# Early loads reordered, and the quantized weight units and FFN groups of tile 0 started two steps sooner in a two-layer sequence kernel

**Profile.** The page is one execution under the profiler, slowest core; times in us unless marked ns, Lnnn a source line. Parts: engine busy times, 40 slices in busy tenths (PEclk is TensorE's granted clock), DMA queues, the critical chain, the costliest instruction groups (busy, mean ns, idle before and its releaser), DMA issues.

```text
span 1266.2 us, 15184 instructions; the slowest of 8 cores (1249.7 to 1266.2 us)
## 1 busy us (share of the span) xinstructions
PE 1057.2 (83%) x4501; PEld 440.9 (35%) x4592; DVE 872.3 (69%) x1268; ACT 590.9 (47%) x890; POOL 179.5 (14%) x131
## 2 busy tenths in 40 slices
PE   3756998358869898799989999998999998966866
PEld 0212333013323333334434444443444443422322
DVE  5477766978657668729785429796428794279985
ACT  3543646454876185444345424345525246142543
POOL 1090003602274332300000000000000000000000
PEclk8878989588979898899999999999999999998998
DMA  7996595686625865785996554352445344211621
GB/s 146 237 208 190 156 246 182 216 254 220 224 89 180 247 200 182 250 223 184 208 227 223 192 184 175 138 180 98 166 173 202 142 150 151 82 59 51 224 100 67
DMA packets 45999, 222.30 MB, mean 176 GB/s; under 512 B 4576, under 2 KB 6752, under 8 KB 32992
## 3 DMA queue, kind: packets, MB, share of 16 engines
q1 hardware_dynamic: 39376, 195.12, 45.8%
q0 software_dynamic: 6544, 26.22, 11.2%
HBM read 202.44 MB, written 38.80 MB: 191 GB/s over the span
## 4 chain that ended last, share of the span: by engine, by line
PE 50%; DVE 19%; DMA 13%; issue 11%; ACT 6%; DVEq 1%; POOL 1%; SPq 0%; ACTq 0%; POOLq 0%
PE PS L499 15%; PE PS L483 14%; DMA MB<-WQ 6%; PE PS L527 3%; PE PS L434 3%; DMA QB<-WQ 3%; PE PS L555 3%; PE PS L596 3%; PE PS L410 3%; PE PS L415 2%; DVE ALF L973 2%; ACT SQQ L1213 2%; DVE FP L884 1%; PE PS L396 1%; DMA WHB<-WH 1%
## 5 line engine op out<-in xcount | busy, mean ns | idle before, releaser
L483 PE MATMUL PS<-XF,FP 128*128 128x512 bf16 x1003 | 234.4, 389 | 15.1 <-DVE X L900 6.3
L499 PE MATMUL PS<-HM,FP 128*128 128x512 bf16 x1005 | 231.5, 385 | 1.9 <-DVE X L900 0.6
L483 PEld LDWEIGHTS PS<-XF,FP 128*128 128x128 bf16 x1024 | 99.9, 100 | 143.7 <-issue 33.7
L499 PEld LDWEIGHTS PS<-HM,FP 128*128 128x128 bf16 x1024 | 100.3, 99 | 125.4 <-issue 9.6
L884 DVE SCALAR_TENSOR_TENSOR FP<-QB,PS 128x512 bf16<-128x512 f32 x128 | 81.5, 682 | 73.5 <-POOL QB L1490 36.7
L1295 ACT ACTIVATE HM<-PS,SM,QS 128x512 bf16<-128x512 f32 x128 | 96.4, 776 | 74.7 <-PE PS L483 74.4
L392 PE MATMUL PS<-SQC,ONES 128*128 128x512 bf16 x115 | 50.9, 443 | 74.2 <-ACT SQQ L1213 63.4
L900 DVE SCALAR_TENSOR_TENSOR X<-PS,QS,X 128x512 f32<-128x512 f32 x64 | 47.4, 747 | 92.0 <-PE PS L499 91.8
L1490 POOL TENSOR_SCALAR QB<-QB,QS 128x1024 f32<-128x1024 f32 x64 | 75.8, 1187 | 174.2 <-DMA QB<-WQ 173.4
L852 DVE TENSOR_REDUCE MX<-MB 128x1 f32<-128x1024 f32 x64 | 75.2, 1208 | 33.9 <-DMA MB<-WQ 33.7
L1194 ACT ACT_TABLE_LOAD x70 | 89.8, 1283 | 4.7 <-DMA SM<-SMI 3.4
(11 more groups left out here) (134 smaller groups left out, 1635.0 us busy)
## 6 DMA issues: line engine op xcount, KB each, us to landing
FP<-QD SPq DMA_DIRECT2D x48, 1024.0 KB, 5.9
MB<-WQ SPq DMA_DIRECT2D x64, 512.0 KB, 6.3
QB<-WQ SPq DMA_DIRECT2D x64, 512.0 KB, 5.9
LW<-KVRD SPq DMA_DIRECT2D x24, 768.0 KB, 5.3
QD<-FP SPq DMA_DIRECT2D x16, 1024.0 KB, 6.0
X<-XT SPq DMA_DIRECT2D x8, 1024.0 KB, 10.1
LW<-WCD SPq DMA_DIRECT2D x8, 1024.0 KB, 5.0
LW<-KVR POOLq DMA_DIRECT2D x8, 768.0 KB, 11.7
```

The lines of the kernel that those rows point to most:

```text
L483: ins = te.matmul(b, w[:, kk, fs], XF[:, kk, :], start=(kk == 0), stop=(kk == KT - 1))
L499: ins = te.matmul(b, w[:, kk, os_], HM[:, kk, :], start=(kk == 0), stop=(kk == 15))
```

**Timings so far.**

| What | Value |
|---|---|
| median of 3 runs | 1268.96 us |
| the profiled execution's own time | 1267.26 us |
| span of its slowest core | 1266.2 us |
| spans of the 8 cores | 1249.7 to 1266.2 us |
| busy PE / DVE / ACT / POOL | 1057.2 / 872.3 / 590.9 / 179.5 us |
| mean granted TensorE clock, slowest core | 0.933 |
| chain that ended last: PE / DVE / DMA / issue | 50% / 19% / 13% / 11% |
| data moved | 222.30 MB, 176 GB/s |

**Computes.**

```python
def reference(x, ...):                       # x: (8, 2048, 1024)
    # layer 0
    y = layernorm(x)
    x = x + (layernorm(minGRU(y, Wz, Wh)) * gamma + beta + y)   # gates, exact scan over time
    x = x + qat_ffn(layernorm(x))
    # layer 1
    x = x + rwkv(layernorm(x), Wk, Wv, Wr, Wo)                  # time mix, scan over time, Wo
    y = layernorm(x)
    return x + tanh(y @ weight @ aux_weight1 @ aux_weight2 + bias)

def fake_quant_weight(w):                    # one scale for a whole matrix
    scale = max(abs(w)) / 127
    return clip(round(w / scale), -128, 127) * scale

def qat_ffn(h):                              # W_fc: 4096 x 1024, W_proj: 1024 x 4096
    h = h @ fake_quant_weight(W_fc).T + b_fc + 2 * (h @ A_fc.T) @ B_fc.T
    h = gelu(h)
    return h @ fake_quant_weight(W_proj).T + b_proj + 2 * (h @ A_proj.T) @ B_proj.T
```

**Change tried.** The tables are rewritten: tile 1 quantizes 12 units instead of 8 and starts them at step 6 instead of 8; the FFN groups start at step 10 of tile 1 instead of 12; the folding products end at step 4 instead of 6. By the tables, 8 groups instead of 4 are done at the end of tile 1, 24 instead of 22 at the end of tile 2 and 44 instead of 40 after step 10 of tile 3, so the tail holds 4 `pr` groups instead of 8. The first loads for the maximum go ahead of tile 1's input, tile 2's input is loaded at step 8 of tile 0 instead of 12, and tile 1's first norm is one step later. Three of the casting loads wait for tile 1's input as well; the gate weights' loads wait for only half of tile 0's input.

```diff
-LN1_AT = {0: {1: range(0, 4), 2: range(4, 8)}, ...
-ROW1_AT = {0: 3, 1: 5, 2: 7}
-NORM1_AT = {0: {4: (0,), 5: (1,), 6: (2,), 7: (3,)}, ...
+LN1_AT = {0: {2: range(0, 4), 3: range(4, 8)}, ...
+ROW1_AT = {0: 4, 1: 5, 2: 7}
+NORM1_AT = {0: {5: (0,), 6: (1,), 7: (2,), 8: (3,)}, ...
-COMP = {0: (0, 0, 0, 0, 0, 0, 0, 2, 3, 3, 3, 3, 2, 2), 1: (2, 2, 2, 2, 2, 2, 2, 0, 0, 0, 0, 0, 0, 0)}
-FILL = {0: (0, 1, 1, 2, 2, 2, 2, 2, 3, 2, 2, 2, 2, 1), 1: (3, 3, 3, 2, 2, 2, 3, 2, 3, 2, 2, 3, 2, 2),
-        2: (2, 2, 2, 0, 0, 0, 0, 0, 0, 0, 0, 0, 0, 0)}
-QUANT = {1: (0, 0, 0, 0, 0, 0, 0, 0, 1, 1, 1, 1, 2, 2), 2: (1, 1, 1, 2, 2, 2, 2, 2, 2, 2, 2, 2, 2, 2),
-         3: (2, 2, 2, 2, 2, 2, 2, 2, 3, 2, 3, 2, 3, 2)}
-FFCAP = {1: (0,) * 12 + (2, 2), 2: (1,) * 8 + (3,) * 6, 3: (1, 2) * 4 + (3,) * 6}
+COMP = {0: (0, 0, 0, 0, 0, 0, 0, 2, 3, 4, 4, 4, 3, 2), 1: (2, 2, 2, 2, 2, 0, 0, 0, 0, 0, 0, 0, 0, 0)}
+FILL = {0: (0, 1, 1, 2, 2, 2, 2, 2, 3, 2, 2, 2, 2, 1), 1: (3, 3, 3, 3, 2, 2, 3, 2, 3, 2, 2, 3, 2, 3),
+        2: (2, 2, 0, 0, 0, 0, 0, 0, 0, 0, 0, 0, 0, 0)}
+QUANT = {1: (0, 0, 0, 0, 0, 0, 1, 1, 1, 1, 2, 2, 2, 2), 2: (1, 1, 1, 1, 2, 2, 2, 2, 2, 2, 2, 2, 2, 2),
+         3: (2, 2, 2, 2, 2, 2, 2, 2, 2, 2, 0, 2, 2, 2)}
+FFCAP = {1: (0,) * 10 + (2, 2, 2, 2), 2: (1,) * 8 + (2, 2, 1, 1, 1, 1), 3: (2,) * 8 + (2, 0, 2, 0, 0, 2)}
...
-Q_EARLY = 28
+Q_EARLY = 32
...
@@ the tail, TensorE @@
             for n in units:
-                lora(n)
-                if n > 57:
-                    pr(0, 1, n - 58)
+                if n not in quant_at[NT - 1, 11][:soon]:
+                    lora(n)
+                if n in (61, 62):
+                    pr(0, 1, n - 57)
...
@@ the tail, VectorE @@
+        for hf, num in late:
+            pr_add(0, hf, num)
         quant(56)
         quant(57)
...
@@ POOL's list @@
-        gw.wait_ge(*XIN[0, 1].at())
+        gw.wait_ge(*XIN[0, 0].at())
...
                     gw.wait_ge(*RED.at(nfill - 1))
+                    gw.wait_ge(*XIN[1, 1].at())
                     cast(A1D, A1b[:], A1T)
...
@@ the list of loads @@
         yw.wait_ge(*WHD[0].at())
+        max_load(0)
+        max_load(1)
         x_half(1, 0)
         x_half(1, 1)
-        for c in range(4):
-            max_load(c)
+        max_load(2)
+        max_load(3)
...
-                if (t, s) == (0, 12):
+                if (t, s) == (0, 8):
                     x_half(2, 0)
                     x_half(2, 1)
-                if (t, s) == (1, 8):
+                if (t, s) == (1, 6):
                     yw.wait_ge(*CE.at(31))
...
-                if (t, s) == (1, 5):
+                if (t, s) == (1, 4):
                     quant_load(0)
```

More of the change, by code:

```diff
@@ L29 @@
 HALF = (slice(0, 4), slice(4, 8))
-LN1_AT = {0: {1: range(0, 4), 2: range(4, 8)}, 1: {3: range(0, 4), 4: range(4, 8)}, 2: {5: range(0, 4), 6: range(4, 8)}}
-ROW1_AT = {0: 3, 1: 5, 2: 7}
-NORM1_AT = {0: {4: (0,), 5: (1,), 6: (2,), 7: (3,)}, 1: {6: (0,), 7: (1,), 8: (2,), 9: (3,)}, 2: {7: (0,), 8: (1,), 9: (2,), 10: (3,)}}
+LN1_AT = {0: {2: range(0, 4), 3: range(4, 8)}, 1: {3: range(0, 4), 4: range(4, 8)}, 2: {5: range(0, 4), 6: range(4, 8)}}
+ROW1_AT = {0: 4, 1: 5, 2: 7}
+NORM1_AT = {0: {5: (0,), 6: (1,), 7: (2,), 8: (3,)}, 1: {6: (0,), 7: (1,), 8: (2,), 9: (3,)}, 2: {7: (0,), 8: (1,), 9: (2,), 10: (3,)}}
 HS_LATE = {6: range(0, 4), 7: range(4, 7)}
 HS_SOON = {3: range(0, 2), 4: range(2, 4), 5: range(4, 5), 6: range(5, 6), 7: range(6, 7)}
-HS_AT = {0: HS_SOON, 1: HS_LATE, 2: {7: range(0, 7)}, 3: HS_SOON}
-COMP = {0: (0, 0, 0, 0, 0, 0, 0, 2, 3, 3, 3, 3, 2, 2), 1: (2, 2, 2, 2, 2, 2, 2, 0, 0, 0, 0, 0, 0, 0)}
-FILL = {0: (0, 1, 1, 2, 2, 2, 2, 2, 3, 2, 2, 2, 2, 1), 1: (3, 3, 3, 2, 2, 2, 3, 2, 3, 2, 2, 3, 2, 2),
-        2: (2, 2, 2, 0, 0, 0, 0, 0, 0, 0, 0, 0, 0, 0)}
-QUANT = {1: (0, 0, 0, 0, 0, 0, 0, 0, 1, 1, 1, 1, 2, 2), 2: (1, 1, 1, 2, 2, 2, 2, 2, 2, 2, 2, 2, 2, 2),
-         3: (2, 2, 2, 2, 2, 2, 2, 2, 3, 2, 3, 2, 3, 2)}
-FFCAP = {1: (0,) * 12 + (2, 2), 2: (1,) * 8 + (3,) * 6, 3: (1, 2) * 4 + (3,) * 6}
+HS_AT = {0: {4: range(0, 3), 5: range(3, 5), 6: range(5, 6), 7: range(6, 7)}, 1: HS_LATE, 2: HS_SOON, 3: HS_SOON}
+COMP = {0: (0, 0, 0, 0, 0, 0, 0, 2, 3, 4, 4, 4, 3, 2), 1: (2, 2, 2, 2, 2, 0, 0, 0, 0, 0, 0, 0, 0, 0)}
[4 more added lines that the diff above has]
+FFCAP = {1: (0,) * 10 + (2, 2, 2, 2), 2: (1,) * 8 + (2, 2, 1, 1, 1, 1), 3: (2,) * 8 + (2, 0, 2, 0, 0, 2)}
 POST_Q, POST_F = 2, 3
@@ L95, in quant_buf, with in_ring @@
     return n % 2 if n < Q_EARLY else (n - Q_EARLY) % 4
-Q_EARLY = 28
+Q_EARLY = 32
 Q_FOUR = (8, 16)
-PAIR_ORDER = [("l", 0), ("l", 1), ("h", 0), ("x", 0), ("l", 2), ("h", 1), ("x", 1), ("l", 3), ("h", 2), ("x", 2),
+PAIR_ORDER = [("l", 0), ("l", 1), ("h", 0), ("x", 0), ("l", 2), ("h", 1), ("x", 1), ("h", 2), ("x", 2),
               ("h", 3), ("x", 3)]
+def in_ring(kind, t):
+    return kind in ("l3", "l4") or (kind, t) == ("l", 3)
 class Ev:
@@ L372, in stat @@
                 tw.wait_ge(*CONST.at())
-                if kind in ("l3", "l4"):
+                if in_ring(kind, t):
                     bank(L, "mean", kind, t)
@@ L396, in stat @@
             te.matmul(bq, ONES[:], SQQ[i][:], start=(kk == 0), stop=(kk == KT - 1)).then_inc(PST.mark(kind, t, kk), 1)
-            if kind in ("l3", "l4") and kk == KT - 1:
+            if in_ring(kind, t) and kk == KT - 1:
                 L.give("mean", kind, t)
@@ L632, in pe @@
                     scale(ended.pop())
-                for e, i in enumerate(ff_at[t, s]):
+                if s == 10 and t > 1 and quants:
+                    lora(quants.pop(0))
+                xs, groups = list(range(KT)) if s == 10 else [], ff_at[t, s]
+                for e, i in enumerate(groups):
                     kind, hf, num, _ = group(i)
-                    if quants and t < NT and e == 2:
+                    if s == 10 and e >= len(groups) - 2:
+                        for kk in xs[:3]:
+                            stat("x", t, kk)
+                        xs = xs[3:]
+                    if quants and s != 10 and e == 2:
                         lora(quants.pop(0))
@@ L640, in pe @@
                         pr(0, hf, num)
-                if quants and t < NT:
+                for kk in xs:
+                    stat("x", t, kk)
+                if quants:
                     lora(quants.pop(0))
@@ L648, in pe @@
                     quants = []
-                if t < NT and s == 10:
-                    for kk in range(KT):
-                        stat("x", t, kk)
                 for kk in LN1_AT.get(t, {}).get(s, ()):
@@ L1122, in dve @@
         quant(59)
-        pr_add(0, 1, 0)
         x1_scale(NT - 1)
[L1125 to L1128, removed]
+        quant(60)
+        quant(61)
+        pr_add(0, 1, 4)
+        quant(62)
+        pr_add(0, 1, 5)
+        quant(63)
+        for m in range(6, KT):
             pr_add(0, 1, m)
```

**Predicted.** The bound was taken to change by stage: VectorE busiest at tile 1's end, PE the limit in tile 3 and the tail. About 7 - 2 + 3 = 8 us gained gave 1261 us, 8 times in 10 between 1248 and 1273.

**Outcome.** Change in run time: +1.3%.

The changed kernel takes 1287.61 us (median of 4 runs, 1283.5 to 1303.29) against 1267.86 us for the kernel before (median of 4 runs): the ratio is 1.013, with a 95% interval of 1.0105 to 1.0154. It is slower by about 16.5 us (0.013 x 1268); 1261 us had been forecast.

The account below looks back on a forecast made before the run.

Parts of the forecast that it names:

- Early loads are worth 3 us.: At the beginning, 31 to 110 us, DMA-busy: reordered loads move no fewer bytes, but transfers starting sooner gain 3 us.
- Four units more in tile 1 cost 3 us, and tiles 2 and 3 give it back; their groups fit into 30 us of idle PE.: Tile 1: VectorE's extra units cost 3 us, about regained in tiles 2 and 3; 7.6 us of fc groups fit idle PE.
- Tile 2 gets as much as before.: Tile 2: its amount of FFN group work on PE stays the same, so no cost was entered for it.
- The tail loses 14.5 us, tile 3 pays 7.3 us, less 2 us.: Tail and tile 3: four pr groups leave, saving 14.5 us; two more in tile 3 cost 7.3; loading tail units costs 2.
- The rival with 1276 us: Tile 1's gates held up by sooner units, tile 3 paying all 7.3 us, tail waiting; about 1276 us, slower chance 0.20.

**Why the prediction was wrong.**

The forecast was 1261 us, 8 us faster; measured was a ratio of 1.013, 16.5 us slower. The main cause is the new tables, which say in which step the folding products, the weight units and the FFN groups stand: with them alone the kernel took 1.0138 times the time of before, about 17.5 us more. The early loads alone gave 0.9949 and tile 2's earlier statistics alone 1.0026. Multiplied, the three make 1.011, against 1.013 for all together.

Inside the tables three parts were told apart: the folding products (about 6 us, a ratio of 1.0047 alone), the units and groups of tiles 1 and 2 (8.1 us more at the tail's last addition), and the shift of FFN groups out of the tail (4.5 us). The first figure is from the run times and the other two from traces; they add up to 18.6 us, near the 17.5 us of the tables alone. Not varied by themselves, and so not told apart, are the number of units in tile 1, the loads for the maximum and the new order of step 10.

- **"Early loads are worth 3 us."** Right in sign: alone they made the kernel faster by some 6 us (3 to 4 us at every stage of the trace behind tile 0). In the changed kernel the lead of 12.5 us at the first reduction is gone at tile 0's norm; 9 us of it go even with the early loads alone.
- **The folding products and tile 2's statistics were left out of the sum.** Four folding products moved into steps 9 to 12 of tile 0, where PE's list has the norm's statistics and tile 1's first gate. That table alone cost a ratio of 1.0047, about 6 us. Tile 2's earlier statistics cost 1.0026 alone, about 3 us, and putting them back in the changed kernel gave about 5 us. Neither had a term.
- **"Four units more in tile 1 cost 3 us, and tiles 2 and 3 give it back; their groups fit into 30 us of idle PE."** This step failed. With the tables alone the first gate of tile 2 is 9.9 us late. Compared on one chip with the kernel that has the new folding products only, by one trace of each, the tables make that gate 6.2 us late, twice the 3 us; four units at 1.28 us on VectorE would be 5.1 us, by estimate. The idle time of PE was itself a wait for VectorE, 29.8 of 30.3 us between 232 and 295 us in the kernel before (total, times, longest):

```profile
PE PS L455 <- DVE FP L884: 29.8, 8, 12.8
```

So it was no free room for work that also needs VectorE. (Over the first 560 us this wait, 35.8 us, is not the largest as the forecast had it: 51.7 us went to the squares that ScalarE makes for the norms.) Starting the same 12 units two steps later made the last gate of tile 1 6.3 us earlier, the first of tile 2 2.1 us earlier, and left tile 2's last gate where it was (355.7 us in both). Tile 2, which has as many units as before, gave nothing back. Tile 3 could have: with its groups and the tail put back, its norm stage, which has four units and three groups fewer than before, took 45.8 us instead of 53.3; with the four pr groups that the change puts there it took 52.9.
- **"Tile 2 gets as much as before."** True of its matmul time and wrong of its end: it lost 8.4 us more with the tables alone. The first unit of the second weight matrix came a step sooner and first in PE's list, and its factor was scaled by ScalarE only then; PE stood still 2.4 us and the next eight matmuls took 2.95 us on core 4 instead of 1.90. Scaling both matrices' factors a step ahead moved the end of the tail by 4 to 5 us, and 3.9 us of gain appear at this place. Pr groups in place of fc groups in steps 8 and 9 stand beside a norm stage that is 4.4 us longer (68.0 against 63.6); handing their banks back sooner took 2.2 us of that off, in the trace alone. The rest of it stays open.
- **"The tail loses 14.5 us, tile 3 pays 7.3 us, less 2 us."** This term failed too, in its sign: forecast was a gain of 5.2 us, and the shift cost 4.5 us. With tile 3's groups and the tail put back, the other tables unchanged, the kernel took 1.0089 times the time of before instead of 1.0171 (same chip, but the latter with the units started two steps later, which changes nothing from tile 3 on: 439.1 and 439.0 us at its first scan). Four pr groups are 14.5 us of matmuls, yet the tail without them was only 7.1 us shorter: PE waited 5.0 us there for a unit that VectorE had behind the norm's subtraction, and the pr group behind the wait took about 2.8 us longer. The same work cost 4.6 us in tile 3's gates and 7.1 us in its norm stage, where the pr groups stand in the way of the norm's statistics and VectorE waited 5.1 and 4.0 us for them.
- **The rival with 1276 us** named two of the mechanisms (PE stops at a low-rank product, the tail waits for its last units), and measured was a still longer time. It blamed the gates of tile 1, where the stop of 4.8 us was real; without it the last gate came 4.6 us earlier, of which 0.7 or 3.7 us were left at tile 2's first gate, depending on the trace compared with. It had no price for the folding products.

The Trainium skill, PSUM — Partial Sum Buffer, section "Engine vs sequencer instructions", says that the queues of ScalarE, VectorE and GpSimd are strict FIFO and that matmuls start in program order. The traces agree: 4.8 us of PE time passed in front of one low-rank product, and the matmuls of the next gate ran directly behind it with no wait of their own. By that rule a product put ahead of a gate is a dependence of the gate.

**What to carry to other kernels.**

Idle time of one engine is room only for work whose other engines have room in the same stretch, and whose first input is ready when its turn comes. Before filler work is moved out of a stretch limited by an engine, look at what it fills there: the tail's groups covered the wait for its units, and without them 5.0 us of that wait was bare. When a change rewrites several tables at once, price every table, the inconspicuous ones too; here the folding products, not priced, cost 6 us.

**What the runs showed of the hardware.**

After a stop PE did not come back at full rate. In tile 3's steps 8 to 11 (499 to 552 us on core 4) the granted clock of the changed kernel is 0.74, against 0.90 in the same steps before, and a pr group took 5.27 us shortly behind an idle time of 7.83 us, against 3.62 us for the group after it; the one directly behind the 5.01 us took 6.52 us, the next 3.63. A wait therefore cost more than its length here.

```profile
core 4: us, PE busy (x) PEld busy (x) DVE busy (x) ACT busy (x) POOL busy (x), PEclk, DMA share, GB/s
465.00:499.00 34.00, 34.00 (x160) 14.28 (x159) 22.15 (x30) 26.53 (x35) 8.95 (x8) 1.00 0.56 177
499.00:552.00 53.00, 37.17 (x149) 14.11 (x148) 40.83 (x50) 17.40 (x30) 13.57 (x11) 0.74 0.55 194
```

In the 34 us ahead of it PE was busy without a gap at a granted clock of 1.00, which is 2.4 GHz; a stretch at 0.5 is 1.2 GHz. The Trainium skill, TensorE: Matmul & The Clock Gate, section "What's actually happening", says that the throttled state is the default and that activity releases it. The trace agrees as far as it goes: 1.00 where PE had no gap, 0.74 where it stopped for 7.83 us and 5.01 us.
